# The expert layers on paired halves of TensorE's columns, with biases as products over 128 rows

**Trace summary.** How to read it: one execution, slowest core, us unless ns; L and a number is a source line. 1 busy time by engine, 2 the same in 40 slices (tenths; PEclk the granted TensorE clock), 3 DMA queues, 4 the chain that set the end, 5 groups by cost and what they waited for, 6 DMA issues and landing times.

```text
span 378.9 us, 6574 instructions; the slowest of 8 cores (377.7 to 378.9 us)
## 1 busy us (share of the span) xinstructions
PE 366.7 (97%) x2209; PEld 283.3 (75%) x2209; DVE 270.3 (71%) x655; ACT 223.9 (59%) x493; POOL 206.4 (54%) x209
## 2 busy tenths in 40 slices
PE   8999999999999999999999999999999999989996
PEld 7876877768678778777777777687666777666786
DVE  3797788679668668767767988846747857882942
ACT  1798667467565565765666763732247696881532
POOL 2467567466666366467386775571247579730500
PEclk9999999999999999999999999999999999999999
DMA  6960102028020010000000000081000000000001
GB/s 180 345 192 2 55 2 70 2 59 218 8 69 2 0 57 0 2 2 0 2 0 3 0 2 3 4 269 34 0 2 1 0 3 0 2 0 0 3 2 56
DMA packets 9523, 15.60 MB, mean 41 GB/s; under 512 B 2705, under 2 KB 6418, under 8 KB 9362
## 3 DMA queue, kind: packets, MB, share of 16 engines
q1 hardware_dynamic: 8946, 14.92, 13.3%
q10 hardware_dynamic: 544, 0.26, 0.2%
HBM read 14.65 MB, written 0.52 MB: 40 GB/s over the span
## 4 chain that ended last, share of the span: by engine, by line
PE 80%; DVE 9%; ACT 5%; issue 3%; DMA 1%; POOL 1%; SPq 0%; DVEq 0%; POOLq 0%; ACTq 0%
PE proj L989 15%; PE ps_w L1100 11%; PE ps_o L1061 7%; PE ps_s L1040 7%; PE ps_o L1055 7%; PE ps_u L1074 5%; PE ps_y_c L2073 4%; PE ps_b_c L2080 2%; PE ps_b_c L2050 2%; PE ps_f_c L1988 2%; PE ps_f_c L2009 2%; DVE qT L586 1%; ACT probs_hi_c L1924 1%; DMA x_sb<-in_x 1%; ACT probs_c L1922 1%
## 5 line engine op out<-in xcount | busy, mean ns | idle before, releaser
L914 POOL TENSOR_TENSOR swapped<-swapped,sin_sb 128x512 f32<-128x512 f32 x40 | 53.2, 1334 | 37.3 <-ACT swapped L790 37.3
L938 POOL TENSOR_TENSOR v_dec_lo<-v_dec,v_dec_hi 128x512 fp32r<-128x512 f32 x28 | 36.3, 1296 | 37.4 <-ACT v_dec_hi L825 36.9
L989 PE MATMUL proj<-xnT_hi,wkq_hi 128*128 128x512 f32 x74 | 43.2, 583 | 0.1
L928 POOL TENSOR_TENSOR q_dec<-qT,outer_sb 128x512 f32<-128x512 f32 x28 | 41.0, 1464 | 4.1 <-DVE qT L586 2.5
L1881 POOL TENSOR_TENSOR probs_lo_c<-probs_c,probs_hi_c 128x512 fp32r<-128x512 f32 (+3 forms) x34 | 33.0, 994 | 9.5 <-ACT probs_hi_c L1924 9.2
L789 ACT ACTIVATE swapped<-proj 64x512 f32<-64x512 f32 x37 | 22.1, 597 | 25.7 <-PE proj L989 25.6
L814 ACT ACTIVATE v_dec<-v_rows,vdecay_sb 128x128 f32<-128x128 f32 x112 | 35.8, 392 | 0.3
L834 ACT ACTIVATE oT_hi<-ps_o 128x512 fp32r<-128x512 f32 x28 | 16.7, 596 | 31.9 <-PE ps_o L1061 31.9
L586 DVE TENSOR_TENSOR qT<-qT,swapped 128x512 f32<-128x512 f32 x32 | 32.6, 1038 | 1.5 <-POOL swapped L914 1.4
L1040 PE MATMUL ps_s<-qT,kT 128*128 128x512 f32 x64 | 33.3, 602 | 0.3 <-DVE qT L586 0.2
L628 DVE TENSOR_TENSOR oT_lo<-ps_o,oT_hi 128x512 fp32r<-128x512 f32 x28 | 19.3, 690 | 18.9 <-ACT oT_hi L834 18.9
(11 more groups left out here) (310 smaller groups left out, 974.7 us busy)
## 6 DMA issues: line engine op xcount, KB each, us to landing
raw_wo<-in_wo SPq DMA_DIRECT2D x4, 512.0 KB, 4.3
w<-in_w SPq DMA_DIRECT2D x2, 1024.0 KB
raw_kq<-in_wkq SPq DMA_DIRECT2D x3, 640.0 KB, 4.5
x_sb<-in_x SPq DMA_DIRECT2D x4, 256.0 KB, 5.3
rope_c<-in_a_rope SPq DMA_DIRECT2D x1, 1024.0 KB, 8.0
decay_sb<-in_decay SPq DMA_DIRECT2D x1, 768.0 KB, 10.2
outer_sb<-in_outer SPq DMA_DIRECT2D x1, 768.0 KB, 11.2
sel_in_c<-in_a_sel SPq DMA_DIRECT2D x1, 768.0 KB, 6.9
```

What stands on the lines that cost most here:

```text
L914: nc.gpsimd.tensor_tensor(swapped[:, r % NSWAP, :], swapped[:, r % NSWAP, :], sin[:, f * HALF:(f + 1) * HALF], ALU.mult)\
L928: nc.gpsimd.tensor_tensor(q_dec[:, s % 2, :, :], qT[:, f, :, i * P:(i + 1) * P], outer[:, g * GROUP:(g + 1) * GROUP, :], ALU.mult).then_in ...
L938: nc.gpsimd.tensor_tensor(v_dec_lo[:, n % 2, :], v_dec[:, n % 2, :], v_dec_hi[:, n % 2, :].bitcast(F32), ALU.subtract)\
L989: last = nc.tensor.matmul(dst, lhs(k, a), rhs(k, b), start=i == 0, stop=i == len(PRODUCTS) - 1)
```

**Old kernel.**

| | before |
|---|---|
| time, median of 3 runs | 380.88 us (380.32 to 381.04) |
| time of the profiled execution | 380.66 us |
| span of its slowest core | 378.9 us (all cores 377.7 to 378.9) |
| granted TensorE clock, mean of each core | 0.997 to 1.0 |
| TensorE (PE) busy | 366.7 us, 97% |
| VectorE (DVE) busy | 270.3 us, 71% |
| ScalarE (ACT) busy | 223.9 us, 59% |
| GpSimd (POOL) busy | 206.4 us, 54% |
| chain of work that ended last | PE 80%, DVE 9%, ACT 5%, issue 3% |

**Task.**

```python
def ffn(x, W_r, b_r, W1, b1, W2, b2):        # x: (4, 1024, 256), normalised; DFF = 1024, K = 64
    weights = einsum('bsd,do->bso', x, W_r).squeeze(-1) + b_r
    topk_vals, topk_idx = top_k(weights, K)
    threshold = topk_vals[:, -1]
    sel_mask = weights > threshold[:, None]
    xg = take_along_axis(x, topk_idx[..., None], axis=1)
    h = gelu(einsum('bkd,df->bkf', xg, W1) + b1)
    blk = einsum('bkf,fd->bkd', h, W2) + b2
    gate = topk_vals > threshold[:, None]
    vals = blk * (take_along_axis(weights, topk_idx, axis=1) * gate)[..., None]
    processed = zeros_like(x).at[bidx, topk_idx].add(vals)
    return processed + x * (~sel_mask)[..., None]
```

**Modification.** The 64 slots become the weights of the first expert product and W1 is what moves, 256 columns at a time; hidden units 0 to 511 go to the lower 64 partitions of the result and 512 to 1023 to the upper 64, by products that use one half of TensorE's columns each and alternate between the halves. The biases are products of a picking matrix `pick` (128 rows, zero but for one row per half) with `b1` and `b2` in tiles of 128 partitions, zero but for their first row (and row 64 of `b1`). Gelu runs over 128 partitions by 256 columns, twice; TensorE turns the result in four blocks of 128 by 128, VectorE copies these, and the second product again goes in pairs, so that each half of the partitions holds a part of the sum. The scattering matrix holds the places twice, in both halves of its partitions, and the scatter adds the two parts. The gate weight is computed for both halves. The turning of places 512 to 1023 moves ahead of the second product, and the twenty products ahead of the gather are gone. GpSimd clears `pick`, `b1` and `b2` at the start of the kernel.

```diff
@@ -39,20 +39,20 @@
         self.w2 = sb("w2", [P, FT, D])
-        self.b1 = sb("b1", [P, FT])
-        self.b2 = sb("b2", [1, D])
+        self.b1 = sb("b1", [P, DFF // 2])
+        self.b2 = sb("b2", [P, D])
         self.before_b = sb("before_b", [P, P], BF16)
         self.ones_b = sb("ones_b", [P, P], BF16)
-        self.ones = sb("ones", [1, CAPACITY])
+        self.pick = sb("pick", [P, 2, CAPACITY])
         self.minus_one_b = sb("minus_one_b", [P, 1], BF16)
         self.slot_no = sb("slot_no", [P, CAPACITY])
         self.ffn_in = ctx.enter_context(nc.semaphore("ffn_in"))
 
     def load_ffn(self, nc, sp, io):
         loads = ((self.br[:, :], io["b_r"].rearrange("(o d) -> o d", o=1).partition_broadcast(P)),
-                 (self.slot_no[:, :], io["slot_no"]), (self.b1[:, :], io["b1"]), (self.wr_cols[:, :], io["wr_cols"]),
+                 (self.slot_no[:, :], io["slot_no"]), (self.b1[0:CAPACITY + 1:CAPACITY, :], io["b1"]), (self.wr_cols[:, :], io["wr_cols"]),
                  (self.w1[:, :, :], io["w1"].rearrange("(k p) f -> p k f", p=P)),
-                 (self.b2[:, :], io["b2"].rearrange("(o d) -> o d", o=1)),
+                 (self.b2[0:1, :], io["b2"].rearrange("(o d) -> o d", o=1)),
                  (self.w2[:, :, :], io["w2"].rearrange("(t p) d -> p t d", p=P)))
...
@@ -525,6 +526,7 @@
             load_weights(2)
+            sp.wait_ge(biases_cleared, CLEARED)
             m.load_ffn(nc, sp, io)
...
@@ -939,16 +941,23 @@
             nc.gpsimd.memset(m.minus_half[:, :], -0.5).then_inc(constants, 1)
-            nc.gpsimd.memset(m.ones[:, :], 1.0).then_inc(constants, 1)
             nc.gpsimd.memset(m.ones_b[:, :], 1.0).then_inc(constants, 1)
             nc.gpsimd.memset(m.minus_one_b[:, :], -1.0).then_inc(constants, 1)
             nc.gpsimd.memset(m.before_b[:, :], 1.0).then_inc(constants, 1)
+            for dst in (m.pick[:, :, :], m.b1[:, :], m.b2[:, :]):
+                nc.gpsimd.memset(dst, 0.0).then_inc(biases_cleared, 1)
             router.clear(pool)
             pool.wait_ge(constants, CONSTANTS)
             root(0)
 
             nc.gpsimd.affine_select(out=m.before_b[:, :], in_=m.before_b[:, :], compare_op=ALU.is_ge, fill=0.0, base=-1,
                                     pattern=[[1, P]], channel_multiplier=-1).then_inc(constants, 1)
+            pool.wait_ge(constants, CONSTANTS + 1)
+            pool.wait_ge(rstd_ready, 1)
+            for i in range(2):
+                pool.wait_ge(biases_cleared, CLEARED + i)
+                nc.gpsimd.memset(m.pick[i * CAPACITY:i * CAPACITY + 1, i, :], 1.0).then_inc(biases_cleared, 1)
+            pool.wait_ge(biases_cleared, CLEARED + 2)
             pool.wait_ge(rope_in[0], ROPE_TABLES * 16)
...
@@ -1223,11 +1233,10 @@
         self.xgT = sb("xgT", [P, DK, CAPACITY])
-        self.xg_weight = sb("xg_weight", [CAPACITY, 1])
-        self.hT = sb("hT", [P, FT, CAPACITY])
-        self.vals_hi = sb("vals_hi", [CAPACITY, D], F32R)
-        self.vals_lo = sb("vals_lo", [CAPACITY, D], F32R)
-        self.scatT = sb("scatT", [CAPACITY, S], F32R)
+        self.xg_weight = sb("xg_weight", [P, 1])
+        self.vals_hi = sb("vals_hi", [P, D], F32R)
+        self.vals_lo = sb("vals_lo", [P, D], F32R)
+        self.scatT = sb("scatT", [P, S], F32R)
         self.table_scrap = sb("gelu_table_scrap", [1, 1])
...
@@ -1246,15 +1255,18 @@
         count, chosen, passed, slot, onehot = places.count, places.chosen, places.passed, places.slot, places.onehot
-        xgT, xg_weight, hT, scatT, table_scrap = places.xgT, places.xg_weight, places.hT, places.scatT, places.table_scrap
+        xgT, xg_weight, scatT, table_scrap = places.xgT, places.xg_weight, places.scatT, places.table_scrap
+        h, hT = sb("h", [P, 2, DFF // 4]), sb("hT", [P, 2, DFF // 4])
         vals_hi, vals_lo = places.vals_hi[:, 0:CO], places.vals_lo[:, 0:CO]
         x_out = sb("x_out", [P, T, CO]) if store_to is not None else None
         banks = [ctx.enter_context(nc.psum_tensor(f"bank{i}_{tag}", [P, 512], F32)) for i in range(8)]
 
-        ps_h, ps_out, ps_scat = banks[0:4], banks[0:4], banks[4:6]
-        ps_pos, ps_weight = banks[6][:, 0:T], banks[6][0:CAPACITY, 128:129]
-        ps_xgT, ps_blk = banks[6][:, 256:256 + DK * CAPACITY], banks[7][0:CAPACITY, 256:256 + CO]
-        QUARTER = FT // len(ps_h)
+        ps_h, ps_hT, ps_out, ps_scat = banks[0:2], banks[2:4], banks[0:4], banks[4:6]
+        ps_pos, ps_weight = banks[6][:, 0:T], banks[6][:, 128:129]
+        ps_xgT, ps_blk = banks[6][:, 256:256 + DK * CAPACITY], banks[7][:, 256:256 + CO]
+        GROUPS = [slice(i * CAPACITY, (i + 1) * CAPACITY) for i in range(2)]
+        PART = DFF // 4
+        BLOCKS = PART // P
         TILES_A_BANK = 2
...
@@ -1325,6 +1339,9 @@
                 beside.fold(dve)
+            for n in range(2):
+                dve.wait_ge(h_turned, n + 1)
+                nc.vector.tensor_copy(hT[:, n, :], ps_hT[n][:, 0:PART]).then_inc(hT_ready, 1)
...
@@ -1355,21 +1372,19 @@
             act.wait_ge(scat_turned, 1)
-            nc.scalar.activation(scatT[:, 0:512], ps_scat[0][0:CAPACITY, :], ACT.Copy).then_inc(scat_ready, 1)
-            for q in range(len(ps_h)):
-                act.wait_ge(h_ready, q + 1)
-                for i in range(QUARTER):
-                    f = q * QUARTER + i
-                    last = nc.scalar.activation(hT[:, f, :], ps_h[q][:, i * CAPACITY:(i + 1) * CAPACITY], ACT.Gelu_apprx_tanh,
-                                                bias=m.b1[:, f:f + 1])
-                last.then_inc(gelu_done, 1)
+            nc.scalar.activation(scatT[GROUPS[0], 0:512], ps_scat[0][0:CAPACITY, :], ACT.Copy)
+            for n in range(2):
+                act.wait_ge(h_ready, n + 1)
+                nc.scalar.activation(h[:, n, :], ps_h[n][:, 0:PART], ACT.Gelu_apprx_tanh).then_inc(gelu_done, 1)
+            nc.scalar.activation(scatT[GROUPS[1], 0:512], ps_scat[0][0:CAPACITY, :], ACT.Copy).then_inc(scat_ready, 1)
+            act.wait_ge(scat_turned, 2)
+            nc.scalar.activation(scatT[GROUPS[0], 512:1024], ps_scat[1][0:CAPACITY, :], ACT.Copy)
+            nc.scalar.activation(scatT[GROUPS[1], 512:1024], ps_scat[1][0:CAPACITY, :], ACT.Copy).then_inc(scat_ready, 1)
             act.wait_ge(weights_gathered, 1)
-            nc.scalar.activation(xg_weight[:, :], ps_weight, ACT.Identity, bias=m.br[0:CAPACITY, 0:1]).then_inc(weights_taken, 1)
+            nc.scalar.activation(xg_weight[:, :], ps_weight, ACT.Identity, bias=m.br[:, 0:1]).then_inc(weights_taken, 1)
             act.wait_ge(weights_taken, 1)
             act.wait_ge(blk_ready, 1)
             nc.scalar.activation(vals_hi, ps_blk, ACT.Copy, scale=xg_weight[:, 0:1]).then_inc(vals_high, 1)
-            act.wait_ge(scat_turned, 2)
-            nc.scalar.activation(scatT[:, 512:1024], ps_scat[1][0:CAPACITY, :], ACT.Copy).then_inc(scat_ready, 1)
             if store_to is not None:
...
@@ -1393,8 +1408,10 @@
             last.then_inc(pos_ready, 1)
-            nc.tensor.matmul(ps_blk, m.ones[:, :], m.b2[0:1, 0:CO], start=True, stop=False)
-            keep_warm(WARM_FFN, banks[5])
+            for n in range(2):
+                for i, rows in enumerate(GROUPS):
+                    nc.tensor.matmul(ps_h[n][rows, 0:PART], m.pick[:, i, :], m.b1[:, n * PART:(n + 1) * PART], start=True, stop=False)
+            nc.tensor.matmul(ps_blk[GROUPS[0], :], m.pick[:, 0, :], m.b2[:, 0:CO], start=True, stop=False)
             pe.wait_ge(router.normed, len(router.arrivals))
...
@@ -1405,25 +1422,33 @@
             pe.wait_ge(xgT_ready, 1)
-            for q in range(len(ps_h)):
-                for i in range(QUARTER):
-                    f = q * QUARTER + i
-                    for k in range(DK):
-                        last = nc.tensor.matmul(ps_h[q][:, i * CAPACITY:(i + 1) * CAPACITY], m.w1[:, k, f * P:(f + 1) * P],
-                                                xgT[:, k, :], start=k == 0, stop=k == DK - 1)
+            for n in range(2):
+                for k in range(DK):
+                    for i, rows in enumerate(GROUPS):
+                        first = (2 * i + n) * PART
+                        last = nc.tensor.matmul(ps_h[n][rows, 0:PART], xgT[:, k, :], m.w1[:, k, first:first + PART],
+                                                start=False, stop=k == DK - 1)
                 last.then_inc(h_ready, 1)
-            for q in range(len(ps_h)):
-                if q == len(ps_h) - 1:
-                    for k in range(DK):
-                        last = nc.tensor.matmul(ps_weight, xgT[:, k, :], m.wr_cols[:, k:k + 1], start=k == 0, stop=k == DK - 1)
-                    last.then_inc(weights_gathered, 1)
-                pe.wait_ge(gelu_done, q + 1)
-                for i in range(QUARTER):
-                    f = q * QUARTER + i
-                    last = nc.tensor.matmul(ps_blk, hT[:, f, :], m.w2[:, f, 0:CO], start=False, stop=f == FT - 1)
+            for k in range(DK):
+                for rows in GROUPS:
```

(27 more changed lines are left out.)

**Estimate beforehand.** TensorE, busy 97% of the span, was taken to bound the kernel, in series with hand-overs to ScalarE and VectorE in both expert layers. Gains of 2.7 + 1.4 + 0.4 = 4.5 us gave 376.4 us, range 374.6 to 379.6.

**Outcome.** The kernel now needs 1.1% less time.

The changed kernel takes 376.35 us (median of 4 runs, 376.11 to 376.91) against 380.88 us, a ratio of 0.9886 with a 95% interval of 0.9869 to 0.9903. The profiled execution took 376.11 us; the span of its slowest core is 374.4 us, where it was 378.9. The mean granted clock of the cores is 0.997 to 1.0, as before.

What follows compares the result with a forecast made beforehand.

Steps and rivals of the forecast that it cites:

- the first product takes 1.85 us in pairs: First expert product, both layers: 16 records 256 columns wide take 3.7 us in turn, 1.85 in pairs.
- open assumption: TensorE in the expert products: two products on separate column halves run at once; no row showed it.
- The second product: Second expert product: halves from 3.7 to 1.85 us in the first layer, about 1.9 to 0.95 in the last.
- Turning h, the places and the gate products: Between the two expert products: this new TensorE work takes about 1.3 us and hides Gelu and VectorE's copies.
- ScalarE's four half copies: Last expert layer, ahead of the values: four copies of 0.59 us each, for which 0.5 us was added.
- first product to values: Expert layers: 5.0 us against 7.7 in the first, 4.1 against 6.0 in the last before 0.5 was added.
- The gather was to start some 0.2 us earlier a layer: Ahead of each gather: paired bias products replace the warm-ups and end about with the one-hot, winning some 0.2 us.
- The step that failed: Ahead of each gather: twenty warm-ups only hold TensorE past the one-hot; replacing them wins some 0.2 us a layer.
- way to a slower end: Expert layers: halves in turn, 3.7 us products, 1.3 us turning, gather 0.5 us later each; near 383 us; slower 0.13.

**Why the prediction was right, and which steps of it were off.**

The prediction was 376.4 us (374.6 to 379.6), faster with a chance of 0.83; the kernel takes 376.35 us against 380.88. The main cause of the gain is that float32 products on the two halves of TensorE's columns run at the same time. With both expert products kept in number, size and order but put on one half (all but one of the second's eight), the gain was gone: 1.0019 of the time before (1.0007 to 1.003), where the changed kernel has 0.9886. With the first product alone on one half it was 0.9969, and its sixteen records took 3.67 us instead of 1.95.

Point by point:

- It was forecast that the first product takes 1.85 us in pairs. It takes 1.95 us to its last record's end, and what follows on TensorE starts after 1.78 us. The overlap was an open assumption there, which no row of the kernel before bore on; it holds.
- The second product was to take 1.85 us in the first expert layer and 0.95 in the last: 1.95 and 1.25 measured. In the last layer its second half starts at 368.00, when VectorE's copy of the turned h, 367.53 to 367.95, is in. The prediction had that copy hidden too; it isn't, where the second product is only half as wide.
- Turning h, the places and the gate products were put at 1.3 us between the products, with Gelu and VectorE's copies hidden behind them; measured 1.30 us in both layers (251.91 to 253.21, 366.12 to 367.42). Ahead of the second product's first weight load there is 0.17 us of nothing, until VectorE's copy of the first half of h is in (253.12 and 367.30), so that copy is not wholly hidden.
- ScalarE's four half copies ahead of the values were put at 0.5 us in the last layer. The gate weight is there at 368.83 and the values start at 368.87, while TensorE ends at 367.42 + 1.25 = 368.67. That is 0.20 us; in the first layer, where the copies are done in time, the values follow the product after 0.10 us, so the copies cost about 0.1 us. This term was too large by 0.4 us, the product ahead of it too small by 0.3 and the hand-over of 0.1 not counted. That these cancel is luck: first product to values took 4.53 us, forecast 4.6; in the first layer 5.13 against 5.0.
- The gather was to start some 0.2 us earlier a layer: 0.28 and 0.26 measured from the choice of rows. From the gather's start to the first product's the changed kernel takes 0.06 and 0.04 us more, for which the prediction had no term; why is open.
- The step that failed is the one that priced the loss of the twenty warm-up products ahead of each gather (`keep_warm(WARM_FFN, ...)` in the diff) as a mere gain of the time in which they held up the gather. It counted nothing for TensorE's clock. Taking the warm-ups out of the kernel before, and nothing else, makes it 394.34 us instead of 380.96: on its slowest core the granted clock is at 0.50 (1.2 GHz) behind the gather, and in the first expert layer the gather and the first product take 6.4 and 6.9 us instead of about 3.8. The changed kernel escapes this because its bias products run over all 128 rows: with the same products over one row, in the same time, it takes 385.43 us, 9.1 more, and is slower than the kernel before (ratio 1.0116). The prediction had the bias products in the warm-ups' place for the sake of the time alone; its range, up to 379.6, and its way to a slower end, halves in turn at near 383 us, left this out. That the clock held, and with it the forecast time, was luck as far as the prediction goes: it gave no reason for bias products over 128 rows rather than one.
- The way to a slower end that it named, both halves one after another with the biases too, was put near 383 us, though its own terms add up to more: 1.0 us in the first layer, 0.9 in the last and 1.0 for the biases, added to 380.9, make 383.8. It was tested in part: with the expert products on one half, biases still on both, the kernel takes 1.0019 of the time before, 381.7 us on a base of 380.96.

**What to carry to other kernels.**

A product with at most 64 output partitions leaves half of TensorE's columns idle; if the sum can be cut in two, putting the parts on the two halves, and letting a later product add them, nearly halves its time, here from 3.67 to 1.95 us for the first expert product. Moving the small side into the weights for it paid here, where the same products without the overlap came out 0.2% slower than the kernel before. The two streams need not alternate strictly: with four records (two float32 products) of each in turn the time stayed the same, with eight of one half first each layer took 0.9 us more. Before warm-up products are taken out, ask what TensorE will be doing there instead, and try the removal alone: a filler that lasts as long may still not hold the clock, as one-row products did not (385.43 us against 376.35).

**What the runs showed of the hardware that was not expected.**

- Records for an idle column half start ahead of earlier records for the busy half, if they stand four further on (starts at 250.644 and 250.650, after four alone, when all eight records of one half came first). In the same run gate records start at 251.57, ahead of records of the first product at 251.78 and 252.21 that stand before them in the program. The Trainium skill, "TensorE: Matmul & The Clock Gate", The mechanism, states that matmuls start and end strictly in program order; for column halves the starts here differ, and the measurement decides. Where in TensorE the limit lies, and whether it counts records or something else, was not tried.
- The same ten bias records, equally long over 1 row and over 128 (1.08 and 0.59 us), are followed by a granted clock of 0.50 during and behind the gather in the one case and of 1.00 in the other.
- Once fallen, in the kernel before without its warm-ups, the granted clock was still at 0.50 between 256 and 260 us, although TensorE was busy in all 12.00 us from 248 to 260.
- In that run one core of eight kept a granted clock of 1.00 through the first expert layer, with the same work and the same 0.58 us idle ahead of the gather as the others.
